# First attention: the value products move from between the maximum and score slots of the even step to behind the score slot of the odd step

## The edit

In the step of an odd slot s the value products of pair s // 2 - 1 now follow the score slot. Before, those of pair s // 2 - 2 preceded the score slot of an even s. After the loop one pair is left instead of two. The save of the previous job's sums follows the exponential of slot 2 of a job instead of slot 1.

```diff
-    TURN_AT, SAVE_AT, ROWS_AT = 3, 1, 5
+    TURN_AT, SAVE_AT, ROWS_AT = 3, 2, 5
...
                 s = step - LAG
                 if s >= 0:
-                    if s % 2 == 0 and s >= 4:
-                        value_products(s // 2 - 2)
                     score_slot(s)
+                    if s % 2 and s >= 3:
+                        value_products(s // 2 - 1)
                     if s % SLOTS == ROWS_AT and s >= SLOTS:
                         turn_rows(s // SLOTS - 1)
                 if i == TURN_AT and 1 <= n <= JOBS:
                     turn_max(n - 1)
-            for v in (JOBS * QB - 2, JOBS * QB - 1):
-                value_products(v)
+            value_products(JOBS * QB - 1)
             turn_rows(JOBS - 1)
```

## The program it belongs to

```python
attn = jax.nn.softmax(jnp.einsum('bhqd,bhkd->bhqk', q, k) * scale, axis=-1)
out = jnp.einsum('bhqk,bhkd->bhqd', attn, v)
```

## Baseline

| what | value |
|---|---|
| median of 3 runs | 3095.26 us (3094.19 to 3102.33) |
| profiled execution | 3116.04 us, span 3114.5 us |
| score and maximum slots, L616, PE | first start 62.5 us, last 469.1 us |
| 240 to 290 us: busy PE, DVE, ACT | 40.15, 41.58, 32.88 us of 50; granted clock 1.00 |
| 100 to 440 us: maximum reductions, L811, DVE | 221, mean 1224 ns |
| 100 to 440 us: exponentials, L765, ACT | 221, mean 1022 ns |
| 100 to 440 us: saving the sums, L753, ACT | 14, mean 598 ns |
| 100 to 440 us: turning the maxima, L703, PE | 14, mean 277 ns |

### Its profile

One profiled execution on the slowest core, in us unless ns is written; L12 is line 12 of the kernel. 1 busy time (PEld: TensorE's weight loads), 2 busy tenths in 40 slices (PEclk: granted clock), 3 DMA queues, 4 the chain that ended last, 5 costly groups with the idle time before them and its releaser, 6 DMA issues. The chain is left out here.

```text
span 3114.5 us, 44436 instructions
## 1 busy us (share of the span) xinstructions
PE 2574.1 (83%) x14549; PEld 1536.6 (49%) x14549; DVE 1684.8 (54%) x3350; ACT 1204.0 (39%) x1930; POOL 1098.8 (35%) x672
## 2 busy tenths in 40 slices
PE   4888885399982752999995796999999999999697
PEld 2333333266661651455553684455555555555344
DVE  6888863365643223566665455566666666665301
ACT  1566671166651221343332221434434444344221
POOL 2000000243433122466664101555555555555200
PEclk7899996686785995899998796999999999999898
DMA  2111100400002460000000000000000000000100
GB/s 48 16 17 17 19 5 5 142 28 24 27 11 67 147 181 21 2 2 2 1 1 2 21 21 15 2 3 1 1 3 1 1 3 1 1 3 1 39 0 14
DMA packets 76815, 71.56 MB, mean 23 GB/s; under 512 B 20715, under 2 KB 64308, under 8 KB 76708
## 3 DMA queue, kind: packets, MB, share of 16 engines
q1 hardware_dynamic: 63060, 52.18, 6.4%
q0 software_dynamic: 4336, 10.44, 1.2%
q10 hardware_dynamic: 9312, 7.54, 0.8%
HBM read 46.31 MB, written 16.78 MB: 20 GB/s over the span
## 5 line engine op out<-in xcount | busy, mean ns | idle before, releaser
L1128 POOL TENSOR_TENSOR L_attn_prob_sum<-L_attn_prob_sum,L_attn_probs 128x1024 f32<-128x1024 f32 x288 | 682.8, 2371 | 268.7 <-ACT L_attn_probs L1354 264.4
L1354 ACT ACTIVATE L_attn_probs<-L_attn_scores 128x1024 f32<-128x1024 f32 x384 | 392.8, 1023 | 625.2 <-PE L_attn_scores L1189 622.0
L1408 DVE TENSOR_REDUCE L_attn_part_max<-L_attn_work 128x1 f32<-128x512 f32 x768 | 521.2, 690 | 193.1 <-PE L_attn_work L1169 188.1
L1206 PE MATMUL L_attn_outs<-L_attn_probs,L_attn_values 128*64 128x512 f32 x1536 | 414.7, 619 | 0.0
L1169 PE MATMUL L_attn_work<-L_attn_keys,L_attn_queries 128*128 128x512 f32 x768 | 347.3, 455 | 38.6 <-DVE L_attn_queries L1402 26.7
L1186 PE MATMUL L_attn_scores<-L_attn_queries,L_attn_keys 128*128 128x512 f32 x768 | 348.9, 454 | 6.9 <-DMA L_attn_queries_b<-L_attn_max_rows 6.3
L811 DVE TENSOR_REDUCE L_attn_part_max<-L_attn_slots 128x2 f32<-128x1024 f32 x256 | 311.2, 1222 | 73.9 <-PE L_attn_slots L616 71.7
L765 ACT ACTIVATE L_attn_probs<-L_attn_slots 128x1024 f32<-128x1024 f32 x256 | 247.6, 1026 | 166.0 <-PE L_attn_slots L616 166.0
L1189 PE MATMUL L_attn_scores<-L_attn_queries_b,L_attn_keys_b 65*128 65x512 f32 x768 | 307.4, 400 | 0.0
L1169 PEld LDWEIGHTS L_attn_work<-L_attn_keys,L_attn_queries 128*128 128x128 f32 x768 | 147.7, 193 | 292.3 <-DVE L_attn_part_max L1408 201.7
L205 POOL MEMSET L_norm_power<- 128x16 f32 x8 | 0.9, 112 | 740.9 <-POOLq L80 737.9
(11 more groups left out here) (304 smaller groups left out, 4116.6 us busy)
## 6 DMA issues: line engine op xcount, KB each, us to landing
L_experts_up<-L_ffn_routed_gate_w SPq DMA_DIRECT2D x48, 128.0 KB
L_experts_up<-L_ffn_routed_up_w SPq DMA_DIRECT2D x48, 128.0 KB
L_experts_down<-L_ffn_routed_down_w SPq DMA_DIRECT2D x48, 128.0 KB
L_attn_keys<-L_stack_k SPq DMA_DIRECT2D x32, 128.0 KB
L_attn_queries<-L_stack_q SPq DMA_DIRECT2D x32, 128.0 KB
L_sorted_x<-L_router_zeros SPq DMA_DIRECT2D x1, 3072.0 KB
L_experts_x_tile<-L_sorted_x ACTq DMA_DIRECT2D x48, 64.0 KB, 2.3
L_sorted_y<-L_experts_y_tile POOLq DMA_DIRECT2D x48, 64.0 KB, 1.9
```

The lines of the kernel that those rows point to most:

```text
L1128: nc.gpsimd.tensor_tensor(prob_sum[b][:, :], probs[:, 0, :] if k == 1 else prob_sum[b][:, :], probs[:, k, :], ALU.add).then_inc(probs_adde ...
L1206: last = nc.tensor.matmul(outs[j * v_width:(j + 1) * v_width, cols], values[b][:, group * g + j, :], probs[:, group * g + j, cols], start= ...
L1354: nc.scalar.activation(probs[:, k, :], scores[:, k % 2, :], ACT.Exp, scale=scale).then_inc(exp_done, 1)
L1408: nc.vector.tensor_reduce(part_max[:, k // 2, k % 2:k % 2 + 1], work[:, bank, :], AX.X, ALU.max).then_inc(work_drained, 1)
```

## Expected

The prediction took the loop of maximum slot, reduction, odd score slot and products to bound a pair at 3.25 us. Terms 23 + 10 + 4 + 3 - 3 = 37 us, some overlapping, gave 3130 us, range 3112 to 3141.

## On the chip

Slower: a run takes 1.5% more time than it did.

| | before | after |
|---|---|---|
| first set of executions, median | 3094.73 us (3092.63 to 3102.33, 4) | 3145.72 us (3131.07 to 3149.81, 4) |
| ratio, 95% interval | | 1.0152 [1.0113, 1.0190] |
| second set, median | 3102.31 us (3093.17 to 3118.76, 25) | 3135.99 us (3132.91 to 3137.17, 4) |
| ratio, 95% interval | | 1.0099 [1.0066, 1.0132] |
| profiled execution, span | 3114.5 us | 3140.7 us |

The kernel became slower. The stage that was changed took 37.5 us more, and the stages behind the second attention took the same. The stretch that holds the second attention was 10.8 us shorter in this execution, though nothing in it was changed; that point turns out to matter.

A forecast was written before the change was run, and what follows sets the result against it.

The forecast's parts named there:

- expected gain: Loop through ScalarE in the first attention: taking out 1.00 us of value products leaves about 2.4 of 3.05 us.
- The terms for each job: First attention, once per job: turning sums 0.65 us (+10 us), turning maxima 0.28 (+4), first products' wait for save 0.2 (+3).
- The last steps: Steps without maximum slots at the end of the first attention: stay bound by exponentials, nothing added.
- forecast sum: First attention's growth: 23 us for 117 pairs, 10, 4 and 3 for job work, 3 already paid; 37 us.
- waits that may overlap: Some of the 37 us added in the first attention may overlap, so the forecast was put at 3130 us.
- the old loop without the products: Loop through ScalarE after the change: about 2.4 us a pair, beside 2.46 us for VectorE alone.
- the 0.97 us of an exponential: Term of the old 3.05 us loop: the even score slot's exponential on ScalarE, followed by 0.10 us of release.
- the base of the sum: Time of the whole kernel before, 3095 us, to which the first attention's change was added.
- The way to the other side: Odd score slot's load held by TensorE's order: VectorE paces pairs at about 2.7 us, total 3054 us; chance of faster 0.05.

## Afterwards

### Why the prediction was right in the stage and wrong in the total

- **Main cause of the slower time.** In the first attention the value products (1.00 us) moved out of a loop through ScalarE, which had set the pair of steps at 3.05 us. They went into another loop: even maximum slot, reduction on VectorE, odd score slot, value products, next maximum slot. That loop takes 3.25 us, as the prediction had summed it. With the reduction halved (1.22 to 0.68 us) in the changed kernel the pair fell to 2.72 us; with the same cut in the kernel before it stayed at 3.04 us. This shows which loop bound each.
- **Where the expected gain went.** The even score slot and the odd maximum slot do start 1 us earlier. The odd score slot cannot follow: it takes the ring place of the even maximum slot, and TensorE stood 1.29 us with its weight loads idle at that point, released by VectorE. The products, which had run during that reduction, now came after it.
- **The terms for each job.** Forecast 0.65 us for turning the sums, 0.28 for turning the maxima, 0.2 for the save; measured +0.59, +0.21 and +0.19 on their pairs. Before, the pairs with the two turns had taken the plain 3.05 us, so the turns had been hidden in slack; the pair with the save had taken 3.14. Measured job: 24.6 us before, 27.0 after, so 117 pairs give (27.0 - 24.6) x 117 / 8 = 35 us.
- **The last steps** were expected to stay bound by exponentials, with nothing added. They grew by 2.4 us: TensorE's weight loads waited 1.63 us for the transfer of the last row of maxima instead of 0.47, and its value products 1.64 us for the save of the sums instead of 0.68.
- **The stage as a whole** grew by 37.5 us in the first pair of traces and 36.0 in the second. The forecast sum was 37, of which 2 were taken off again for waits that may overlap. That the sum fits so well is in part luck: its terms came to 35 us and not 37, and the 2.4 us of the last steps, which it had put at nothing, made up for it.
- **Two readings in the prediction that do not hold** and did not change the forecast: the old loop without the products comes to 2.05 us by its own terms, not to about 2.4; and the 0.97 us of an exponential is half of a row of two merged ones, where a single one takes 1.02 us and the release behind it 0.05.
- **The step that failed: the base of the sum and the width around it.** The prediction put 3095 us as the time of the kernel before and added the stage's change to it, with a range up to 3141 us; the first four executions after the change had a median of 3145.72 us. But 3095 us was the median of three executions of a program whose executions reach from 3085 to 3119 us. The median of 35 later ones is 3105.2 us, and the 37 us of the stage on top of that give 3142 us, already outside the range. The page before hinted at it: its profiled execution took 3116.04 us, 21 us more than that first median, and the prediction never asked where those 21 us were. The spread lies in the second attention, which the change does not touch: one and the same program took 447.7 us for the stretch up to its output in an execution of 3116.04 us and 416.7 in one of 3084.64 us, at a mean granted clock in that stage of 0.74 and 0.85. With that stage left out, the kernel before spreads over 1.9 us, the changed one over 4.0 us, and the change costs 39.6 us.
- **What the two sets of medians say.** The difference was 51 us in the first set (ratio 1.0113 to 1.0190) and 33.7 us in the second (1.0066 to 1.0132). The stage gives 36 to 39 us, and full executions of the two kernels at the same mean granted clock lie 37 to 41 us apart. The four of the first set after the change took 3131.07 us at 0.900, 3142.31 at 0.896, 3149.14 at 0.893 and 3149.81 at 0.892: the remaining 14 us of that set go with the granted clock. That they lie in the second attention of these four is argued from the other runs; only the one of 3142.31 us has a trace.
- **The way to the other side** (the odd score slot's load held by TensorE's own order, so that VectorE sets the pace at 2.7 us) did not occur. The load at 0.05 us behind the reduction's end had been a wait for the reduction.

The trace after shows products that stood behind the odd score slot, with 1.29 us of idle weight loads, though their last exponential had ended 2 us before they began (252.04 and 254.17 us). The Trainium skill, TensorE: Matmul & The Clock Gate, section The mechanism, says that matmuls start and end in program order, and only weight loads may be pulled ahead. The trace agrees.

The second attention's mean granted clock lies between the two levels, at 0.74 and 0.85 in two executions. The Trainium skill, TensorE: Matmul & The Clock Gate, section HAM oscillation — how this bites in real kernels, tells how a matmul stretch broken by waits for transfers goes back and forth between the two levels and pays each time. The second attention agrees in that it has time at both levels. That waits are what makes the clock fall there was not tried.

### What to carry to other kernels

Taking work out of the loop that binds is half of a count; the other half is which loop it enters, and that loop must be summed through the ring's reuse waits, with everything that used to fit into its idle time (here 2.4 us a job, of which 1.0 us was such work). Here the products' inputs were ready, but they stood behind the instruction that waits longest, and their whole 1.00 us was added to the loop; how much of it would fit in front of that instruction was not tried.

Before giving a range in microseconds, compare the profiled execution with the median of the times. If they differ by more than the margin of the range (here 21 us against the 11 between 3130 and 3141), look for the stage that differs, and widen the range by it.

### What the runs showed of the hardware

In this kernel one stage differed by 31 us between two executions of one program: the second attention ran at a mean granted clock of 0.74 or 0.85, while the first attention, at 1.00 from 140 us on, kept its length within 1.3 us (415.8, 415.4 and 414.5 us). The stretch behind the second attention's output, at a mean granted clock of 0.94 from 1203 us on, kept its length within 3 us (2154.9 to 2157.5 us in six traces).
